# Queries and keys transposed by DMA instead of by TensorE, in a fused attention and FP4 feed-forward kernel

## The diff under test

The 16 TensorE transposes of a unit (eight for q in slot 4, eight for k in slot 6), ScalarE's copy into `qT` and VectorE's copy into `kT` are gone. SyncE issues two DMA transposes of 128 x 1024 16-bit elements in a new stage `tr`, one unit after a2, ahead of the unit's load of the next tile. All attention stages have one unit more of lag: 83 units, of which 0 to 10 are without attention. `qk16` has two buffers, `vbuf` three sequences in place of two, the squares a buffer of their own, and the v projection always uses bank BA.

```diff
-    LAG = dict(xs=0, wg=0, wt=1, wd=GU_TILES, a1=1, a2=2, attn=KB + 2, post=KB + 3)
+    LAG = dict(xs=0, wg=0, wt=1, wd=GU_TILES, a1=1, a2=2, tr=3, attn=KB + 3, post=KB + 4)
...
-        qk16 = sb("qk16", [P, 2 * H, 4, HD], F16)
+        qk16 = sb("qk16", [P, 2, 2 * H, 4, HD], F16)
...
-        vbuf = sb("vbuf", [P, 2 * KB, D])
+        vbuf = sb("vbuf", [P, 3 * KB, D])
...
+        def kT_landed(t):
+            return d_kT[(t // KB) % 2][t % 2], 16 * (KB // 2 * (t // KB // 2) + t % KB // 2 + 1)
...
+                if "tr" in on_:
+                    t = u - LAG["tr"]
+                    flat = qk16[:, t % 2, :, :, :].rearrange("p h f d -> p (h f d)")
+                    wait(sp, "act_a2", "hi_k", t)
+                    wait(sp, "lo_a2", "lo_k", t)
+                    if t % KB == 0:
+                        wait(sp, "pe_sc", f"s{KB - 1}1", (t // KB - 1) * KB - 1)
+                    if t % (NQ // P) == 0:
+                        wait(sp, "pe_sc", f"s{KB - 1}1", (t // (NQ // P) - 2) * (H // GH) - 1)
+                    sp.dma_start_transpose(k_columns(t), flat[:, PAIRS * P:2 * PAIRS * P]).then_inc(kT_landed(t)[0], 16)
+                    sp.dma_start_transpose(q_columns(t), flat[:, 0:PAIRS * P]).then_inc(qT_landed(t)[0], 16)
...
                     if j == 0:
-                        wait(pe, "vec_a2", "kT", (a // KB) * KB + KB - 1)
-                        wait(pe, "act_a2", "qT", (a // (H // GH)) * (NQ // P) + NQ // P - 1)
+                        for t in (2, 1):
+                            pe.wait_ge(*kT_landed((a // KB + 1) * KB - t))
+                            pe.wait_ge(*qT_landed((a // (H // GH) + 1) * QT - t))
...
-                def qk_transposes(which):
...
-                    for p in range(PAIRS):
-                        c = (which * PAIRS + p) * P
-                        last = pe.transpose(view[:, p * P:(p + 1) * P], flat[:, c:c + P], ident16[:])
-                    last.then_inc(S["pe_a2"], 1)
...
-                    if slot == 4 and "a2" in on_:
-                        qk_transposes(0)
...
-                    if slot == 6 and "a2" in on_:
-                        qk_transposes(1)
...
-                    wait(act, "pe_a2", "kT", ta2 - 1)
+                    if ta2 >= 2:
+                        act.wait_ge(*kT_landed(ta2 - 2))
+                        act.wait_ge(*qT_landed(ta2 - 2))
...
-                    act.activation(q_columns(ta2), transposed_qk(on_).rearrange("p (h n) -> p h n", h=PAIRS), ACT.Copy)\
-                       .then_inc(S["act_a2"], 1)
...
-                def store_kT():
...
-                        dve.tensor_copy(k_columns(ta2), transposed_qk(on_).rearrange("p (h n) -> p h n", h=PAIRS))\
-                           .then_inc(S["vec_a2"], 1)
```

More of the change, by code:

```diff
@@ L76, in attention_and_fp4_ffn @@
         ident = sb("ident", [P, P])
-        ident16 = sb("ident16", [P, P], F16)
         wqkv_hi, wqkv_lo = sb("wqkv_hi", [P, DC, 3 * D], F32R), sb("wqkv_lo", [P, DC, 3 * D], F32R)
@@ L99, in attention_and_fp4_ffn @@
         rnorm = sb("rnorm", [P, 2 * H])
+        sq = sb("sq", [P, 2 * H, HD])
         qkn = sb("qkn", [P, 2 * H, HD])
-        qk16 = sb("qk16", [P, 2 * H, 4, HD], F16)
+        qk16 = sb("qk16", [P, 2, 2 * H, 4, HD], F16)
         kT = sb("kT", [P, 2 * PAIRS, SEQ], F16)
         qT = sb("qT", [P, 3 * PAIRS, NQ], F16)
-        vbuf = sb("vbuf", [P, 2 * KB, D])
+        vbuf = sb("vbuf", [P, 3 * KB, D])
         vst = sb("vst", [P, KB, GH, 2 * HD])
@@ L155, in attention_and_fp4_ffn @@
             "pe_a1": ["qk", "v"],
-            "pe_a2": ["qT", "kT"],
-            "pe_sc": [f"s{j}{p}" for j in range(KB) for p in range(2)],
+                        "pe_sc": [f"s{j}{p}" for j in range(KB) for p in range(2)],
             "pe_pv": [f"o{j}" for j in range(KB)],
@@ L163, in attention_and_fp4_ffn @@
             "act_a1": ["square"],
-            "act_a2": ["hi_q", "hi_k", "qT"],
+            "act_a2": ["hi_q", "hi_k"],
             "act_exp": [f"e{j}{p}" for j in range(KB) for p in range(2)],
@@ L170, in attention_and_fp4_ffn @@
             "vec_a1": ["qk", "v", "rot_s", "ssq", "clamp"],
-            "vec_a2": ["norm", "kT"],
+            "vec_a2": ["norm"],
             "vec_wt": ["wgu"],
@@ L208, in attention_and_fp4_ffn, with qT_landed @@
         d_osb = sem("d_osb")
+        d_kT = [[sem(f"d_kT{b}{i}") for i in range(2)] for b in range(2)]
+        d_qT = [[sem(f"d_qT{b}{i}") for i in range(2)] for b in range(3)]
+        QT = NQ // P
+        def kT_landed(t):
+            return d_kT[(t // KB) % 2][t % 2], 16 * (KB // 2 * (t // KB // 2) + t % KB // 2 + 1)
+        def qT_landed(t):
+            return d_qT[(t // QT) % 3][t % 2], 16 * (QT // 2 * (t // QT // 3) + t % QT // 2 + 1)
         d_out = sem("d_out")
@@ L229, in low_parts @@
                 heads = slice(which * H, (which + 1) * H)
-                dst = qk16[:, heads, 1::2, :] if which == 0 else qk16[:, heads, 2:4, :]
-                hi = qk16[:, heads, 0::2, :] if which == 0 else qk16[:, heads, 0:2, :]
+                dst = qk16[:, t % 2, heads, 1::2, :] if which == 0 else qk16[:, t % 2, heads, 2:4, :]
+                hi = qk16[:, t % 2, heads, 0::2, :] if which == 0 else qk16[:, t % 2, heads, 0:2, :]
                 eng.tensor_tensor(dst, qkn[:, heads, None, :].broadcast_to([P, H, 2, HD]), hi,
                                   ALU.subtract).then_inc(S["lo_a2"], 1)
[L235 to L241, removed]
         def v_bank(on_):
-            return BA[:, 0:D] if "attn" in on_ else scores[:, 1, 0, 0:D]
+            return BA[:, 0:D]
         def tail(on_):
@@ L326, in _ @@
             pe.wait_ge(d_const, 16 * N_CONST)
-            pe.wait_ge(su_vec, 3)
+            pe.wait_ge(su_vec, 2)
             def unit(u, on_):
@@ L451, in aux @@
                         wait(pe, "vec_a1", "v", ta1 - 1)
-                        if "attn" in on_:
-                            wait(pe, "vec_a2", "kT", ta2 - 1)
                         project_parts(BA[:, 0:2 * D], (xT_hi, xT_lo), (wqkv_hi, wqkv_lo), slice(0, 2 * D), "pe_a1")
@@ L457, in aux @@
                     if slot == 3 and "a1" in on_:
-                        if "attn" in on_:
-                            wait(pe, "vec_a1", "qk", ta1)
+                        wait(pe, "vec_a1", "qk", ta1)
                         project_parts(v_bank(on_), (xT_hi, xT_lo), (wqkv_hi, wqkv_lo), slice(2 * D, 3 * D), "pe_a1")
@@ L549, in unit @@
                     wait(act, "vec_a2", "norm", ta2)
-                    wait(act, "pe_a2", "kT", ta2 - 1)
+                    if ta2 >= 2:
+                        act.wait_ge(*kT_landed(ta2 - 2))
+                        act.wait_ge(*qT_landed(ta2 - 2))
                     for which in range(2):
                         heads = slice(which * H, (which + 1) * H)
-                        dst = qk16[:, heads, 0::2, :] if which == 0 else qk16[:, heads, 0:2, :]
+                        dst = qk16[:, ta2 % 2, heads, 0::2, :] if which == 0 else qk16[:, ta2 % 2, heads, 0:2, :]
                         act.activation(dst, qkn[:, heads, None, :].broadcast_to([P, H, 2, HD]), ACT.Copy)\
@@ L571, in unit @@
                     wait(act, "vec_a1", "qk", ta1)
-                    if "attn" in on_:
-                        wait(act, "lo_a2", "lo_k", ta1 - 1)
-                    act.activation(squares(on_), qk[:].rearrange("p (h d) -> p h d", d=HD), ACT.Square)\
+                    wait(act, "vec_a1", "ssq", ta1 - 1)
+                    act.activation(sq[:], qk[:].rearrange("p (h d) -> p h d", d=HD), ACT.Square)\
                        .then_inc(S["act_a1"], 1)
                 exps(4)
[L577 to L580, removed]
-                    act.activation(q_columns(ta2), transposed_qk(on_).rearrange("p (h n) -> p h n", h=PAIRS), ACT.Copy)\
-                       .then_inc(S["act_a2"], 1)
                 exps(5)
@@ L638, in _ @@
             dve.wait_ge(d_const, 16 * N_CONST)
-            dve.tensor_copy(ident16[:], ident[:]).then_inc(su_vec, 1)
-            dve.wait_ge(su_vec, 3)
+            dve.wait_ge(su_vec, 2)
             def unit(u, on_):
@@ L723, in add_v_bias @@
                             wait(dve, "pool_attn", "v_tail", a)
-                        dve.tensor_tensor(vbuf[:, bass.ds(ta1 % (2 * KB), 1), :], v_bank(on_)[:, None, :],
+                        dve.tensor_tensor(vbuf[:, bass.ds(ta1 % (3 * KB), 1), :], v_bank(on_)[:, None, :],
                                           qkvb[:, None, 2 * D:3 * D], ALU.add).then_inc(S["vec_a1"], 1)
@@ L740, in squared_norms @@
                         wait(dve, "act_a1", "square", ta1)
-                        dve.tensor_reduce(ssq[:], squares(on_), AX_X, ALU.add).then_inc(S["vec_a1"], 1)
+                        dve.tensor_reduce(ssq[:], sq[:], AX_X, ALU.add).then_inc(S["vec_a1"], 1)
                         wait(dve, "vec_a1", "ssq", ta1)
@@ L893, in unit @@
                     weight_tiles()
-                    store_kT()
                 else:
@@ L988, in v_blocks @@
```

(2 more changed lines are left out.)

## The computation

```python
q = _rotate(q, sin, cos); k = _rotate(k, sin, cos)
q = q / jnp.maximum(jnp.linalg.norm(q, axis=-1, keepdims=True), EPS)
k = k / jnp.maximum(jnp.linalg.norm(k, axis=-1, keepdims=True), EPS)
attn = jax.nn.softmax(jnp.einsum('bhqd,bhkd->bhqk', q, k) * SCALE, axis=-1)
out = jnp.einsum('bhqk,bhkd->bhqd', attn, v)
...
x = _layernorm(x + out @ out_w.T + out_b)
h = silu(fp4_linear(x, w_gate)) * fp4_linear(x, w_up)
x = _layernorm(x + fp4_linear(h, w_down))
```

## The kernel as it stood

| what | value |
|---|---|
| time of the profiled execution | 1830.39 us |
| its span | 1828.4 us |
| TensorE busy | 1638.5 us (90%) |
| VectorE busy | 1499.6 us (82%) |
| ScalarE busy | 1322.4 us (72%) |
| GpSimd busy | 880.1 us (48%) |
| DMA queue of SyncE | 84800 packets, 62.68 MB, 11.0% of 16 engines |
| chain that ended last | VectorE 34%, TensorE 32%, issue 14%, ScalarE 10%, GpSimd 8% |
| 0 to 132 us: TensorE, VectorE, ScalarE busy | 63.35, 102.69, 40.02 us |
| 600 to 1200 us: TensorE, VectorE, ScalarE busy | 581.63, 520.48, 478.84 us |
| store of a 256 KB tile (osb), issue to landing | 2.0 us |
| GpSimd's copy of x, waiting for the store of y (600 to 1200 us) | 72.3 us in 24 waits |

### Its profile

How to read it: one execution, slowest core, us unless ns; L and a number is a source line. 1 busy time by engine, 2 the same in 40 slices (tenths; PEclk the granted TensorE clock), 3 DMA queues, 4 the chain that set the end, 5 groups by cost and what they waited for, 6 DMA issues and landing times.

```text
span 1828.4 us, 32081 instructions
## 1 busy us (share of the span) xinstructions
PE 1638.5 (90%) x11426; PEld 837.9 (46%) x11426; DVE 1499.6 (82%) x3031; ACT 1322.4 (72%) x1745; POOL 880.1 (48%) x824
## 2 busy tenths in 40 slices
PE   3468899999999999999999999999999999999745
PEld 2332244454444444454444444454444454444445
DVE  7875378888888888888888888888888887777786
ACT  2249987877788787877787787877787777777301
POOL 5665555545554555555554555555554551111121
PEclk7669999999999999999999999999999999999877
DMA  2000110111011111111011111111011101111100
GB/s 65 20 29 26 38 38 28 42 35 42 30 39 37 40 37 31 42 35 41 28 41 35 42 37 32 41 35 42 27 42 35 41 30 32 34 36 35 41 23 12
DMA packets 84958, 64.72 MB, mean 35 GB/s; under 512 B 8512, under 2 KB 75968, under 8 KB 84800
## 3 DMA queue, kind: packets, MB, share of 16 engines
q1 hardware_dynamic: 84800, 62.68, 11.0%
HBM read 37.49 MB, written 25.17 MB: 34 GB/s over the span
## 4 chain that ended last, share of the span: by engine, by line
DVE 34%; PE 32%; issue 14%; ACT 10%; POOL 8%; DVEq 1%; DMA 0%; SPq 0%; POOLq 0%; ACTq 0%
PE bank L375 16%; PE pv L361 8%; ACT prob L521 8%; PE scores L346 5%; DVE ex L626 4%; DVE am L620 4%; POOL rot_c L971 4%; DVE sc L621 3%; DVE xn L628 2%; POOL rnorm L980 2%; DVE qk L716 2%; DVE rot_s L735 2%; DVE ri L622 2%; DVE hqT_lo L832 2%; DVE h L823 2%
## 5 line engine op out<-in xcount | busy, mean ns | idle before, releaser
L521 ACT ACTIVATE prob<-scores 128x1024 f32<-128x1024 f32 x1024 | 990.9, 1027 | 184.0 <-PE scores L346 176.5
L361 PE MATMUL pv<-prob,vst 128*32 128x512 f32 x4096 | 546.4, 605 | 0.7
L980 POOL TENSOR_TENSOR rnorm<-ssq,mhalf 128x32 f32<-128x32 f32 x64 | 347.3, 5427 | 18.1 <-DVE ssq L743 17.7
L346 PE MATMUL scores<-qT,kT 64*128 64x512 f16 x2048 | 329.5, 384 | 27.6 <-ACT prob L521 22.8
L346 PEld LDWEIGHTS scores<-qT,kT 64*128 64x128 f16 x2048 | 67.5, 94 | 490.0 <-ACT prob L521 335.6
L971 POOL TENSOR_TENSOR rot_c<-rot_c,rot_s 128x512 f32<-128x512 f32 x64 | 86.8, 1357 | 215.3 <-DVE rot_s L735 215.3
L375 PE MATMUL bank<-wgu_hi,xqT_hi 128*128 128x352 f32 x464 | 161.9, 349 | 0.3 <-DVE xqT_lo L807 0.3
L967 POOL TENSOR_TENSOR rot_c<-qk,cosb 128x512 f32<-128x512 f32 x64 | 92.5, 1445 | 130.6 <-DVE qk L716 130.6
L375 PE MATMUL bank<-wgu_hi,xqT_lo 128*128 128x352 f32 x464 | 149.5, 322 | 0.0
L375 PE MATMUL bank<-wgu_lo,xqT_hi 128*128 128x352 f32 x464 | 149.4, 322 | 0.0
L232 POOL TENSOR_TENSOR qk<-qkn,qk 128x512 f16<-128x512 f32 x112 | 129.2, 1175 | 37.1 <-ACT qk L554 37.0
(11 more groups left out here) (131 smaller groups left out, 3219.8 us busy)
## 6 DMA issues: line engine op xcount, KB each, us to landing
attn_outT<-osb SPq DMA_DIRECT2D x64, 256.0 KB, 2.0
xT_s<-in_xT SPq DMA_DIRECT2D x64, 128.0 KB, 2.2
oraw<-attn_outT SPq DMA_DIRECT2D x128, 64.0 KB
osum<-attn_outT SPq DMA_DIRECT2D x128, 64.0 KB
xb<-in_x SPq DMA_DIRECT2D x64, 128.0 KB, 2.0
out<-y SPq DMA_DIRECT2D x64, 128.0 KB, 1.7
x<-in_gate_up_w SPq DMA_DIRECT2D x11, 128.0 KB, 2.0
prob<-in_qkv_wT SPq DMA_DIRECT2D x1, 768.0 KB, 4.7
```

The source lines that it names most:

```text
L346: last = pe.matmul(scores[:, p, ab, :], kT[rows, k_pair + p, j * P:(j + 1) * P], qT[rows, q_pair + p, :], start=True, stop=True, tile_posi ...
L361: last = pe.matmul(pv[r:r + 2 * HD, :], vst[:, j, hh, :], prob[:, j % 2, hh, :], start=j == 0, stop=j == KB - 1, tile_position=(0, r))
L521: act.activation(prob[:, j % 2, 2 * p:2 * p + 2, :], scores[:, p, :, :], ACT.Exp, scale=SM_SCALE).then_inc(S["act_exp"], 1)
L980: pool.tensor_tensor(rnorm[:], ssq[:], mhalf[:].broadcast_to([P, 2 * H]), ALU.pow)\
```

## Measured

New time over old: 1.0056, so slower.

The changed kernel takes 1840.87 us (median of 5 runs, 1840.22 to 1842.63) against 1830.54 us (5 runs): slower, ratio 1.0056, 95% interval 1.0042 to 1.0071. The forecast was 1820 us, range 1801 to 1850, and faster: the time lies inside the range, and it moved the other way.

A forecast was written before the change was run, and what follows sets the result against it. Full units were taken as bound by a 25.76 us chain through VectorE, TensorE's projections and ScalarE's tanh, the fill by a transpose-and-copy loop. Terms -3 - 14 - 4 + 10.5 - 3 = -13.5 us, about 11 kept: 1820 us, range 1801 to 1850.

The forecast's parts named there:

- Full units: Steady stretch: 3 us of removed work per unit lies off the chain; 0 to 0.2 us each, 3 us in all.
- The fill, 14 us to be saved: Units before attention: without the loop of transposes and copies, 11.7 us a unit becomes about 10.3, 14 us over ten.
- The extra unit: 7.5 us forecast (10.5 less 3): Added unit of lag: costs 10.5 us, but takes one a1 and a2 out of a full unit, 3 us back.
- The first attention units: Attention units without feed-forward yet: they lose ScalarE's 1.03 us copy, 4 us saved in all.
- The transposes hide: DMA queue: at up to 4 us each the two transposes hide, having a whole unit to land.
- The rival with over 8 us each: DMA queue: transposes over 8 us each delay x's load and y's store; about 1895 us; slower given 0.28.

## Afterwards

### Why the prediction was wrong

The main cause of the loss is in the fill, the units ahead of the first attention unit (the first 132 us before): the change carries two companions of the transposes that cost more than the transposes gain. With the DMA transposes and their buffers alone (v in a bank of its own in the fill, attention at its old lag) the kernel took 1821.5 us, 8.8 less than the 1830.3 of the kernel before. The extra unit took that to 1832.0 us (+10.5), and the bank that v now shares with q and k to 1840.9 us (+8.9). That is the measured 10 us.

- **Full units: right.** The forecast said that the 3 us of removed work per full unit lie off the chain and are worth 0 to 0.2 us. They were worth nothing: a full unit took 25.76 us before, 25.78 after and 25.76 with the transposes alone; VectorE's idle time in front of the low part of xqT rose from 0.60 to 1.23 us instead.
- **The fill, 14 us to be saved: wrong, and the largest false term.** The forecast held that "there low parts, transposes, the q copy, transposes and the k copy form a loop from unit to unit", of 11.7 us, and that VectorE's own work of 10.3 us would remain. TensorE's 82.3 us of idle time in front of the transposes was read as a loop's wait; it only said that TensorE waited for VectorE. The loop of the fill runs through VectorE's sum of squares, GpSimd's power function (5.43 us), the bias addition, the sine rotation and the low parts. The transposes and both copies fitted beside the 5.43 us, and VectorE still stood idle 1.22 us after the k copy. With the transposes alone on DMA a fill unit takes 12.14 us, as before: of the 14 us nothing was saved there. The chain of waits of one fill unit would have shown it.
- **The shared bank: missing from the sum.** The change drops the second bank for v in units without attention, and with it adds a wait for the q and k bias addition. The prediction has no term for it. The v projection then stands on the loop, 1.66 us of matmuls, of which 0.88 us a unit remain, since the sine rotation, which no longer runs beside GpSimd's product, is shorter (1.64 us before, 0.68 after). Undoing it alone gave 8.9 us; doing it alone to the kernel before cost 5.0 us, since there, with the transposes still on TensorE, a part of the fill units took 12.34 us and not 13.0 (the six matmuls at 2.4 GHz, 1.06 us).
- **The extra unit: 7.5 us forecast (10.5 less 3), 10.5 to 13.4 us measured.** It was priced as a shortened fill unit of 10.5 us; a fill unit is 12.14 us, or 13.02 with the shared bank. The 3 us back for a unit without a1 and a2 came (from the 54th to the 64th block 229.2 us in place of 232.3, most of it in one unit of 23.20 us for 25.71). But the extra unit also lays the down weights' first tile into the first attention unit, which takes 22.24 us against 19.69 without it, from the copy of v to its last copy out. The next two units give 1.2 us of that back, so 1.3 us stay by the sixth block, and 3.1 us where v has its own bank (116.83 against 113.76 us).
- **The first attention units: right in kind, 4 us forecast and 8.7 measured.** ScalarE's exponentials are on the chain there. The forecast took off the 1.03 us copy into `qT`, which pushed them back; it left out eight transposes a unit that also stood on the chain (0.45 to 0.55 us), and the hand-over from the fill, where the last `kT` copy (0.70 us) stood right in front of the first scores. With the transposes alone, the second to fifth attention units took 1.2 to 1.4 us less each, the sixth 1.0, and 2.4 us were won by the end of the first.
- **The transposes hide: right.** Each lands 3.3 us after its issue (256 KB, median; at most 4.8), and with the transposes alone a fill unit is as long as before. The rival with over 8 us each is refuted; its 1895 us don't follow from its own terms either, since 1 us in each of 50 full units and 3 us in each of ten fill units on top of 1820 make 1900. The Trainium skill, "Advanced Engine Details and Errata", section "X-Bar Transpose (TRN2)", says that transposing DMAs are as fast as regular ones. This trace does not agree: a plain store of 256 KB lands in 2.0 us here, though it goes to DRAM and the transposes stay on chip, and the 33.6 MB of transposes took about as much of the DMA engines' time (from 11.0 to 21.9% of it) as the other 62.7 MB.

Still open are small shares. The 48 intervals between the 6th and the 54th block add 1.7 us in the changed kernel. Two long units make 0.7 of it (26.20 and 26.07 us); in each SyncE's issue of the store of `osb` took 0.80 and 0.69 us instead of 0.33, but the kernel before has such issues too (0.89 and 0.82 us) without a long unit, so this is not shown to be the cause. The rest is 0.02 us in each of the others. The costs of the bank and the extra unit also don't simply add: the bank costs 8.9 us with the extra unit and 6.0 without. The spans of the profiled executions give 7.4 and 5.5 us, and 1.7 us of that difference lies in the first 31 us; why the start went differently is open.

### What to carry to other kernels

Take apart what a change brings along: a lag, a bank, a buffer. Here the named part gained 8.8 us and two companions lost 19. A pipeline's fill has its own loop, so read the chain of waits of one unit there; idle time of an engine in front of an instruction says that it waited, not that removing that instruction shortens the wait's loop. Here a stage one unit later cost one whole fill unit at the fill's price, less the 3 us that it took out of a full unit, and it shifted which one-off work meets which unit.

### What the runs showed of the hardware

- **Taking work off TensorE can slow what stays.** From 26 to 118 us the mean granted clock was 0.63 before and 0.52 with the transposes alone on DMA; from 81 to 93.4 us it was 0.64 before and 0.50 after, which is 1.2 GHz throughout. A matmul of 128 x 256 in the fill took 0.41 us at 1.2 GHz and 0.28 us at 2.4 GHz. Off the chain this costs nothing (fill units of 12.14 us at either clock); on the chain it was 1.66 against 1.06 us for six matmuls. The Trainium skill, "TensorE: Matmul & The Clock Gate", Part 1, says that TensorE is throttled by default and that activity releases the throttle. This case agrees: with less work on TensorE the granted clock fell from 0.63 to 0.52.
- **A DMA transpose costs its issuer more.** SyncE was busy 1.28 us with each of k and 1.34 us with each of q, against 0.33 us for the plain store of 256 KB. The fill units were as long as before (12.14 us), so it did no harm there.
- **VectorE was held up beside GpSimd, and GpSimd was not.** The same sine rotation on VectorE took 1.64 us while GpSimd multiplied q and k by the cosines, and 0.68 us when it came after that. GpSimd's product took 1.26 us beside it and 1.28 us without.
